# Expert layers: one product for rows and logits, a choice of experts by comparisons, and weights as the stationary side of the first product

## The diff under test

Rows and logits come from one product per channel tile. Its moving side is the unit matrix with the gate table beside it; the tables and mh_w have their mean over the channels taken out once, in layer 1, so no correction by the mean follows. The two best experts are found by maxima and comparisons; shares are computed later, from the two best logits. In the loops VectorE copies the expert's first weights to a fixed buffer, these blocks of 128 x 128 are the stationary side, the transposed tokens (128 columns) move, and the hidden activations come out transposed, so that they are the stationary side of the second product without a transpose of their own. In layer 1 the second product follows one chunk behind the first instead of two. ScalarE's loop is unrolled.

```diff
+    behind = 1 if layer == 1 else 2
+    ahead_w = 1 if layer == 1 else 2
...
-    h = [hidden_bufs.take(inner * P) for _ in range(2)]
-    ht = [hidden_bufs.take(inner, P) for _ in range(2)]
+    ht = [hidden_bufs.take(inner, P) for _ in range(2 * behind)]
+    up_w = [hidden_bufs.take(CT, width) for _ in range(ahead_w)]
...
     def sync(sp):
         for u in range(UNITS):
-            if memory:
-                sp.wait_ge(moved.sem, moved(1))
-            else:
-                sp.wait_ge(rows_ready.sem, rows_ready(u + 1))
+            sp.wait_ge(rows_ready.sem, rows_ready(u + 1))
...
     def gpsimd(pool):
+        if layer != 1:
+            nc.gpsimd.tensor_copy(k.gate_first[:, 0:n], gate_w[:, 0, :])
+            nc.gpsimd.tensor_copy(k.gate_last[:, MOST - n:], gate_w[:, 1, :])
+            pool.drain().then_inc(gates_ready.sem, 1)
...
-        lag = DEPTH + 2
+        lag = DEPTH + behind
...
     def tensor(pe):
-        for ct in range(CT):
-            mm = nc.tensor.matmul(bank(7)[:, 0:n], k.ones, gate_w[:, ct, :], start=ct == 0, stop=ct == CT - 1)
-        if memory:
-            for ct in range(CT):
-                mm = nc.tensor.matmul(bank(5)[:, 0:CH], k.ones, k.mh_w[:, ct, :], start=ct == 0, stop=ct == CT - 1)
-        mm.then_inc(sums_psum.sem, 1)
+        if layer == 1:
+            for i, table in enumerate([*k.gates, k.mh_w]):
+                out = bank(i // 4 + 6)[:, i % 4 * MOST:i % 4 * MOST + table.shape[-1]]
+                for ct in range(CT):
+                    mm = nc.tensor.matmul(out, k.mean_m, table[:, ct, :], start=ct == 0, stop=ct == CT - 1)
+            mm.then_inc(sums_psum.sem, 1)
...
             for tt in range(TT):
-                for ct in range(CT):
-                    nc.tensor.transpose(row_psum(u, tt)[:, ct * P:(ct + 1) * P], k.X[:, ct, u * UNIT + tt * P:u * UNIT + (tt + 1) * P], ident)
-            for tt in range(TT):
                 t = u * TT + tt
-                x = k.X[:, :, t * P:(t + 1) * P]
-                for ct in range(CT):
-                    mm = nc.tensor.matmul(bank(6)[:, t * n:(t + 1) * n], x[:, ct], gate_w[:, ct, :], start=ct == 0, stop=ct == CT - 1)
+                out = bank(u % 2 * 4 + tt)
+                nc.tensor.matmul(out[:, 0:piece], k.X[:, 0, t * P:(t + 1) * P], gate_and_unit[:, MOST:MOST + piece], start=True, stop=False, skip_group_check=True)
+                mm = nc.tensor.matmul(out[:, P:P + piece], k.X[:, 1, t * P:(t + 1) * P], gate_and_unit[:, MOST - n:MOST + P], start=False, stop=True, skip_group_check=True)
             mm.then_inc(rows_psum.sem, 1)
...
+        pe.wait_ge(rows_ready.sem, rows_ready(UNITS))
         pe.wait_ge(mask_ready.sem, mask_ready(1))
...
         def step(j, q, at):
             s = q % 2
             if at < chunks:
-                e = expert(j)
                 pe.wait_ge(xct_ready.sem, xct_ready(j + 1))
-                if layer == 1 and at >= 1:
-                    pe.wait_ge(h_ready.sem, h_ready(j))
-                elif layer != 1 and at >= 2:
-                    pe.wait_ge(h_ready.sem, h_ready(j - 1))
-                if memory:
-                    for ct in range(CT):
-                        mm = nc.tensor.matmul(up_bank(s)[:, ct * 256:(ct + 1) * 256], xct[:, ct, :], w1[:, ct, bass.ds(e, 1), :], start=True, stop=True)
-                else:
-                    for b in range(up_banks):
-                        for ct in range(CT):
-                            mm = nc.tensor.matmul(up_bank(s)[:, b * 512:(b + 1) * 512], xct[:, ct, :], w1[:, ct, bass.ds(e, 1), b * 512:(b + 1) * 512], start=ct == 0, stop=ct == CT - 1)
+                pe.wait_ge(w_ready.sem, w_ready(j + 1))
+                if at >= 2:
+                    pe.wait_ge(ht_ready.sem, ht_ready(j - 1))
+                for f in range(blocks):
+                    for ct in ([f // 2] if memory else range(CT)):
+                        at_w = f % 2 if memory else f
+                        mm = nc.tensor.matmul(up_block(s, f), up_w[q % ahead_w][:, ct, at_w * P:(at_w + 1) * P], xct[:, ct, :], start=memory or ct == 0, stop=memory or ct == CT - 1)
                 mm.then_inc(up_done.sem, 1)
             if at + 1 < chunks:
                 turn_rows(j + 1, (q + 1) % DEPTH)
-            if 1 <= at <= chunks:
-                pe.wait_ge(h_ready.sem, h_ready(j))
-                if at >= 2:
-                    pe.wait_ge(ht_ready.sem, ht_ready(j - 1))
-                for f in range(inner):
-                    mm = nc.tensor.transpose(k.PS[:, 3 + f // 4, (f % 4) * P:(f % 4 + 1) * P], h[1 - s][:, f * P:(f + 1) * P], ident)
-                mm.then_inc(ht_psum.sem, 1)
-            if at >= 2:
-                e = expert(j - 2)
...
+            if at >= behind:
+                e = expert(j - behind)
...
     def vector(dve):
...
-        if not memory:
-            V.tensor_reduce(red, probs, AX.X, ALU.max)
...
-        for t in range(TILES):
-            V.max(top[:, t, :], probs[:, t, :])
-        dve.drain()
-        for t in range(TILES):
-            V.max_index(k.IDX[:, t, :], top[:, t, :], probs[:, t, :])
...
+        values = probs
+        for c, top in enumerate((best, second)):
+            V.tensor_reduce(top, values, AX.X, ALU.max)
+            dve.drain()
+            V.tensor_tensor(own[c], values, spread(top, 2, n), ALU.is_equal)
+            dve.drain()
+            V.tensor_tensor(own[c], own[c], spread(backwards, 1, TILES), ALU.mult)
+            dve.drain()
+            V.tensor_reduce(red, own[c], AX.X, ALU.max)
+            dve.drain()
+            V.tensor_tensor(own[c], spread(backwards, 1, TILES), spread(red, 2, n), ALU.is_equal)
+            dve.drain()
+            if c == 0:
+                V.scalar_tensor_tensor(prod, own0, -1e30, probs, ALU.mult, ALU.add)
+                dve.drain()
+                values = prod
...
-        if memory:
-            V.engine_nop().then_inc(shifted.sem, 1)
-            dve.wait_ge(rows_ready.sem, rows_ready(UNITS))
-            for t in range(TILES):
-                V.scalar_tensor_tensor(rows[:, t, :], query_sum, shift[:, t:t + 1], rows[:, t, :], ALU.mult, ALU.add)
-            dve.drain().then_inc(moved.sem, 1)
...
+        def bring_weights(j, q, first):
+            e = dve.value_load(k.EXPERT[0:1, bass.ds(j, 1)], min_val=0, max_val=n - 1)
+            if not first:
+                dve.wait_ge(up_done.sem, up_done(j - ahead_w + 1))
+            V.tensor_copy(up_w[q % ahead_w], w1[:, :, bass.ds(e, 1), :].rearrange("p t a f -> p t (a f)")).then_inc(w_ready.sem, 1)
...
         def step(j, q, at):
-            s = q % 2
             if at + 1 < chunks:
                 copy_in(j + 1)
-            if 1 <= at <= chunks:
-                copy_hidden(j - 1, 1 - s)
-            if at < chunks:
-                make_hidden(j, s)
-            if at >= 2:
-                copy_out(j - 2, (q - 2) % DEPTH, at < DEPTH + 2)
+            if at + ahead_w < chunks:
+                bring_weights(j + ahead_w, (q + ahead_w) % DEPTH, False)
+            if layer == 4 and at < chunks:
+                gate_hidden(j, q)
+            if at >= behind:
+                copy_out(j - behind, (q - behind) % DEPTH, at < DEPTH + behind)
...
     def scalar(act):
...
-        with act.Fori(0, chunks // 2) as i:
-            for s in range(2):
-                act_chunk(i * 2 + s, s)
+        for j in range(chunks):
+            out = ht[j % (2 * behind)]
...
```

More of the change, by code:

```diff
@@ L120, in __init__ @@
         self.XU = self.SQ[1]
-        self.WS = sb("WS", P, 9344)
-        self.IDX = sb("IDX", P, TILES, 8, dtype=U32)
+        self.WS = sb("WS", P, 9376)
+        self.IDX = sb("IDX", P, TT, 8, dtype=U32)
         self.PLACE = sb("PLACE", P, TILES * 4, dtype=I32)
@@ L127, in __init__ @@
         self.PS = ctx.enter_context(nc.psum_tensor("PS", [P, 8, 512], F32))
-        small = Carver(self.WS, 0, 9344)
-        self.ident, self.mean_m, self.ones, self.ltri = (small.take(P) for _ in range(4))
+        small = Carver(self.WS, 0, 9376)
+        self.gate_last = small.take(MOST)
+        self.ident = small.take(P)
+        self.gate_first = small.take(MOST)
+        self.mean_m, self.ones, self.ltri = (small.take(P) for _ in range(3))
         self.iota = small.take(PIX)
@@ L650, in layer_experts @@
     inner = {1: 8, 4: 2, 5: 4, 7: 4}[layer]
-    up_banks = hidden // 512
+    width = 256 if memory else hidden
+    blocks = 4 if memory else hidden // P
+    behind = 1 if layer == 1 else 2
+    ahead_w = 1 if layer == 1 else 2
     act_fn = {1: ACT.Gelu_apprx_tanh, 4: ACT.Gelu, 5: ACT.Silu, 7: ACT.Gelu}[layer]
@@ L670, in layer_experts @@
     rstd, shift = keep.take(TILES), keep.take(TILES)
-    gate_sum, counts, n_chunks, ends, first = (keep.take(n) for _ in range(5))
+    backwards, n_chunks, ends, first = (keep.take(n) for _ in range(4))
+    total, expo = keep.take(TILES), keep.take(TILES)
+    lifted = keep.take(TILES, n) if layer == 1 else None
     chunk_of = keep.take(TILES * 2)
@@ L676, in layer_experts @@
```

(125 more changed lines are left out.)

35 lines of the change are left out of this document (17 added, 18 removed).

## The program it belongs to

```python
# x: 2048 tokens of 256 channels; n = 8, 8, 8, 16 experts in layers 1, 4, 5, 7
rows = layernorm(x)                       # mean and variance over the 256 channels
logits = rows @ gate_w                    # 256 x n
probs = softmax(logits)                   # layer 7: sigmoid of the chosen logits, no softmax
share, chosen = top_k(probs, 2)           # layers 4 and 5: the two shares made to sum to 1
# layer 7 first projects: rows = rows @ mh_w
for e in (chosen[0], chosen[1]):          # for every token
    up = rows @ w1[e]                     # 256 x 1024 (layer 1), 512 (layers 4, 5), blocks for layer 7
    h = act(up + b1[e])                   # layer 4: act(first half) * second half; b1 only in layer 1
    x += share * (h @ w2[e] + b2[e])      # layer 7 projects the sum by mg_w; b2 only in layer 1
```

## Baseline

| | value |
|---|---|
| median of 3 runs | 2097.25 us (2097.19 to 2098.65) |
| time of the profiled execution | 2097.15 us |
| its span in the profile | 2095.3 us |
| TensorE busy, share of the span | 1584.9 us, 76% |
| TensorE weight loads | 1052.4 us, 50% |
| VectorE busy | 1007.1 us, 48% |
| ScalarE busy | 698.8 us, 33% |
| GpSimd busy | 328.0 us, 16% |
| mean granted TensorE clock | 0.835 |
| mean of one weight load for the second product (L864) | 191 ns |

### One profiled run, no edit

The page is one execution under the profiler, slowest core; times in us unless marked ns, Lnnn a source line. Parts: engine busy times, 40 slices in busy tenths (PEclk is TensorE's granted clock), DMA queues, the critical chain, the costliest instruction groups (busy, mean ns, idle before and its releaser), DMA issues.

```text
span 2095.3 us, 21760 instructions
## 1 busy us (share of the span) xinstructions
PE 1584.9 (76%) x6178; PEld 1052.4 (50%) x6179; DVE 1007.1 (48%) x1867; ACT 698.8 (33%) x1220; POOL 328.0 (16%) x384
## 2 busy tenths in 40 slices
PE   5877549999995788766677664896489964776894
PEld 2554445767673545433334224464457742365782
DVE  3233352222224546439999995444533343255552
ACT  2233322333333464243433412232223323112442
POOL 0000002222211000000000000463044400004660
PEclk9877559999997799877878876898589977867997
DMA  8000051110102000123333325124411120111223
GB/s 287 1 0 0 9 192 36 33 35 31 35 20 88 0 0 1 78 94 101 102 118 94 111 70 201 63 86 128 161 58 63 61 95 27 28 40 59 89 82 128
DMA packets 91429, 152.07 MB, mean 73 GB/s; under 512 B 22701, under 2 KB 70510, under 8 KB 90222
## 3 DMA queue, kind: packets, MB, share of 16 engines
q1 hardware_dynamic: 74062, 107.66, 15.5%
q0 software_dynamic: 15744, 43.01, 6.3%
q10 hardware_dynamic: 1568, 0.71, 0.1%
HBM read 116.45 MB, written 34.90 MB: 72 GB/s over the span
## 4 chain that ended last, share of the span: by engine, by line
PE 59%; DVE 19%; DVEq 7%; ACT 6%; DMA 3%; issue 3%; SPq 1%; ACTq 1%; POOL 0%; POOLq 0%
PE PS L843 13%; PE PS L864 11%; DVE W L2137 7%; DVEq L2135 4%; PE PS L852 4%; PE PS L464 3%; PE PS L203 3%; PE PS L839 3%; PE PS L1302 2%; PE PS L793 2%; PE PS L862 2%; PE PS L825 2%; PE PS L505 2%; DMA W<-rows_y 2%; DVE W L2131 1%
## 5 line engine op out<-in xcount | busy, mean ns | idle before, releaser
L756 POOL DMA_INDIRECT S<-rows_x,SOURCE x164 | 158.9, 969 | 1268.4 <-DVE SOURCE L1029 1198.4
L843 PE MATMUL PS<-W,S 128*128 x624 | 295.9, 608 | 6.4 <-DVE S L1034 3.6
L864 PE MATMUL PS<-W,S 128*128 x1092 | 254.9, 380 | 0.4 <-DVE S L1059 0.4
L2028 PE MATMUL PS<-W,WS 128*128 128x512 f32 x256 | 163.6, 798 | 94.0 <-DVE W L2140 94.0
L1034 DVE COPY S<-PS 128x256 f32<-128x256 f32 x164 | 69.6, 424 | 318.0 <-PE PS L825 318.0
L760 POOL DMA_INDIRECT rows_y<-S,TARGET x164 | 161.2, 983 | 379.5 <-DVE S L1057 226.8
L864 PEld LDWEIGHTS PS<-W,S 128*128 128x128 f32 x1092 | 198.8, 191 | 23.0 <-issue 1.0
L843 PEld LDWEIGHTS PS<-W,S 128*128 128x128 f32 x624 | 120.6, 195 | 111.3 <-issue 105.8
L1137 ACT ACTIVATE S<-PS 128x512 f32<-128x512 f32 (+1 forms) x125 | 66.3, 530 | 282.6 <-PE PS L843 199.4
L2028 PEld LDWEIGHTS PS<-W,WS 128*128 128x128 f32 x256 | 62.9, 258 | 186.7 <-DVE W L2140 111.1
L2137 DVE TENSOR_TENSOR_SCAN W<-W 128x2048 f32<-128x2048 f32 x32 | 141.6, 4424 | 2.4
(11 more groups left out here) (411 smaller groups left out, 2382.4 us busy)
## 6 DMA issues: line engine op xcount, KB each, us to landing
W<-in_w SPq DMA_DIRECT2D x2, 8192.0 KB, 25.1
W<-rows_y SPq DMA_DIRECT2D x32, 512.0 KB, 7.4
W<-in_w SPq DMA_DIRECT2D x4, 4096.0 KB, 13.0
W<-rows_bc SPq DMA_DIRECT2D x32, 512.0 KB, 5.0
WS<-rows_bc SPq DMA_DIRECT2D x32, 512.0 KB, 4.1
rows_x<-S SPq DMA_DIRECT2D x16, 512.0 KB, 5.8
W<-in_w SPq DMA_DIRECT2D x2, 2048.0 KB, 18.6
S<-rows_x,SOURCE POOLq DMA_INDIRECT x164, 2.8
```

Of the source, the lines that this page charges most:

```text
L756: pool.indirect_dma_start(xc[j % DEPTH], None, k.dram["rows_x"], bass.IndirectOffsetOnAxis(k.SOURCE[:, j:j + 1], 0)).then_inc(xc_loaded[j ...
L843: mm = nc.tensor.matmul(up_bank(s)[:, b * 512:(b + 1) * 512], xct[:, ct, :], w1[:, ct, bass.ds(e, 1), b * 512:(b + 1) * 512], start=ct == ...
L864: mm = nc.tensor.matmul(out[:, 0:CH], ht[s][:, f, :], w2[:, bass.ds(e, 1), f, :], start=f == 0, stop=f == inner - 1)
L2028: mm = nc.tensor.matmul(bank(ct), ident, h_all[g % 2][:, ct, n % group, :], start=False, stop=n == states - 1)
```

## Timing with the edit

New time over old: 0.9529, so faster.

| | before | after |
|---|---|---|
| median | 2097.22 us (4 runs, 2097.19 to 2098.65) | 1996.03 us (4 runs, 1991.59 to 2010.05) |
| ratio of the means, 4 runs before and 6 after | | 0.9529, 95% interval 0.9488 to 0.9571 |
| time of the profiled execution | 2097.15 us | 2010.05 us |
| its span | 2095.3 us | 2007.9 us |
| TensorE busy | 1584.9 us | 1497.2 us |

The change takes 101.2 us off the median. The profiled execution of the changed kernel is its longest one, and its layer 0, which the change doesn't touch, took 14.3 us longer than in the profile before. So the two profiles are compared stretch by stretch. In the table, "ahead" runs from the end of the last addition to x of the layer before to the start of the first gather; "loop" runs from there to the start of the loading of the results. All boundaries are read from the chain of waits.

The account below looks back on a forecast made before the run. TensorE was taken to set the pace in layers 1, 4 and 5, nearly so in 7; 34 + 8.5 + 17 + 22 + 32 less 6, about 108 us, plus 3 for the lag, gave about 1986 us, 8 in 10 between 1960 and 2018.

Parts of the forecast that it names:

- the short products: First product in the loops, 32 instructions of 128 columns for 8 of 512: not quite at the columns' pace, 6 us lost.
- Layer 1, forecast 34 us for the transposes: Layer 1's loop: transposing of the hidden activations goes, 0.87 us in each of 39 chunks, 34 us.
- Layer 4, forecast 8.5 us, and layer 5, 17 us: Loops of layers 4 and 5: transposes go, 0.22 and 0.44 us a chunk, 8.5 and 17 us.
- 3 us from the shorter lag in layer 1: Layer 1's loop: second product one chunk behind the first instead of two, 3 us gained.
- Layer 7, forecast 22 us: Layer 7's loop: from 2.93 to about 2.45 us a chunk with GpSimd's gather and scatter, 22 us over 47 chunks.
- Ahead of the loops, forecast 32 us: Before the loops of layers 1, 4, 5 and 7: about 35 us less, less 3 us for later shares.
- Rows and logits: Ahead of the loops of layers 1, 4 and 5: one product saves about 1.4 us in each of three units.
- the shorter choice: Ahead of the loops: choosing experts without the 2.27 us of index searches and their like, about 4 us a layer saved.
- centring the tables: Ahead of layer 1's loop: taking the mean out of the tables costs some 4 us.
- the correction of the rows and the store behind it: Ahead of layer 7's loop: correction goes, so the store of 5.49 us starts earlier, some 13 us in all.
- The weight copies fit behind TensorE: VectorE in the loops: copies of at most about 1 us, some 2.3 in layer 1, stay hidden; may disturb GpSimd.
- The way to end slower: Layers 1, 4, 5: 2496 short products at a load's 191 ns, not 108, add 207 us, about 2190 us; slower 0.04.

## Afterwards

### Why the prediction was right in the whole, and where its steps missed

The forecast was 1986 us, between 1960 and 2018; 1996.03 us was measured. The main cause of the 101 us is that TensorE no longer transposes the hidden activations in loops that it bounds: with as many transposes put back into the changed kernel, and nothing else, the loops of layers 1, 4 and 5 got 34.3, 8.3 and 16.5 us longer, 59.1 us in all. Another 36.9 us come from what stands ahead of the loops and 16.6 from the loop of layer 7, and the short products of the first three loops cost 10.1. That the total came within 10 us is in part luck, as misses cancel: layer 7 and the short products together brought 9.5 us less than forecast, and what stands ahead of the loops 4.9 us more.

- **Layer 1, forecast 34 us for the transposes.** Measured 34.3. It was computed as 39 chunks by 0.87 us of TensorE time, from a chain without a gap. The loop as a whole got 30.0 us shorter, since the first product's 32 short instructions take 3.57 us where 8 long ones took 3.43. By 39 chunks that is 5.5 us in layer 1 alone, where the forecast had 6 us for all layers. Layers 4 and 5 pay another 2.3 us each (1.78 against 1.72 us a chunk), so this term was 10.1 us.
- **Layer 4, forecast 8.5 us, and layer 5, 17 us.** With the transposes put back 8.3 and 16.5 us. The whole loops got 8.1 and 12.3 us shorter. In layer 4 the pace, from 3.02 to 2.87 us a chunk, gives only about 6 of the 8.1; the other 2 were gained before the fourth chunk, where TensorE's granted clock was 0.70 and before the change 0.63: the second chunk's first product took 2.13 instead of 3.77 us. Layer 5 had the opposite: in the kernels without weight copies and with SyncE's gathers in layer 7 its loop took 162.4 us, 14.2 less than before the change, and the granted clock of its first 19 us was 0.78 there and 0.66 in the profile of the changed kernel.
- **3 us from the shorter lag in layer 1.** Hardly found. Before the change layer 1's loop took 330.74 us. With the transposes put back it took 335.03, 4.3 more, and the short products alone explain 5.5. That leaves 1.2 us for the lag and everything else. A TensorE that is never idle has the same work to do whatever the lag; this is the likely reason, but no run changed the lag alone.
- **Layer 7, forecast 22 us because TensorE's work of a chunk falls from 2.6 to 1.9 us and GpSimd then sets 2.45 us.** Measured 16.6. GpSimd does set the pace, as forecast, but at 2.55 us: 0.97 and 0.99 us of issuing and two gaps of 0.30. With the gathers issued by SyncE the loop fell by a further 24.1 us to TensorE's 2.01 us a chunk. What the prediction had passed over is the gap in the old loop, 2.93 us a chunk against 2.62 of work, though it stood in the chain as "issue". It hangs on the expert's number that TensorE read ahead of the first product: the kernel before without that read and the address that hangs on it lost the gaps of 0.3 to 0.6 us and 0.2 us of the product, and its loop took 133.20 us, the changed kernel's 133.22. So this alone gives the whole gain of layer 7 with the transposes still there, and with the transposes put back the changed kernel's loop took only 0.3 us more. Whether leaving out the transposes alone would have been enough too was not tried; 2.93 less 0.44 us would be 2.49, an estimate, and that also is under GpSimd's 2.55.
- **Ahead of the loops, forecast 32 us.** Measured 36.9, by the traces. The kernel with the new part ahead and the old loops kept these stretches within 1.1 us of the changed kernel's, so this part stands by itself. The terms were sized wrongly. Rows and logits, forecast at 1.4 us in each of three units, saved 9.0 us in layer 5, as two of three units' products left the chain; the shorter choice, forecast at about 4 us, saved 2.6 there; the later shares cost 0.9 us there, about as forecast. In layer 1, where about 4 us were to be left, it was 2.0: centring the tables takes 7.0 us (from 273.51 to 280.53 us) where the old sums took 1.0, and 4 us were forecast for it. Layer 4 saved 3.9 us less than layer 5 (6.6 against 10.5). Of these, 2.8 us stood there before the change, as the granted clock under its first products was 1.00 (2.4 GHz) in layer 4 and 0.50 (1.2 GHz) in layer 5. The other 1.1 us are what is left of a wait of 2.2 us that was off the chain before: VectorE now reaches the tables before the rows are stored (7.92 us of the store on the chain). Layer 7 gave 17.7 us where 13 were forecast; the correction of the rows and the store behind it, 14.0 us of the chain before, are off the chain, as forecast.
- **The weight copies fit behind TensorE.** Nearly so: without them the loops were at most 2.1 us shorter. The prediction sized them by copies from PSUM, 1 us for 1024 columns, which was too much: from SBUF they take 694 ns. They do disturb GpSimd, as it warned: the gather takes 1.27 us instead of 0.97 in layer 4, where it has room, and on average 0.99 in layer 7, where it has none.
- **The way to end slower, short products held by their weight loads at 191 ns.** It didn't happen: the records of the loads have a mean of 192 ns while products follow each other in 111.6 ns. The Trainium skill, "TensorE: Matmul & The Clock Gate", section "Step-by-step: what each phase is for", says that weight loads are pulled ahead of matmuls in flight; the trace agrees by these two numbers.

### What to carry to other kernels

Where the chain of waits shows an engine without gaps, its instructions can be priced one by one, and 34 us forecast came out as 34.3; where it shows small gaps called "issue" every chunk, these are the first thing to explain, since here a single register read, with its address, was worth as much in layer 7 as all of the new loop. Before counting what one engine saves, sum up what the next one needs for each chunk, its gaps included: behind GpSimd's 2.55 us, 0.44 us a chunk of transposes put back into layer 7 cost 0.3 us in 47 chunks. And a profile should be compared by stretches, since an untouched layer alone differed by 14 us between the two profiles.

### What the runs showed of the hardware

- **VectorE's copies from SBUF to SBUF hold up GpSimd's DMA issues.** In the timeline of the changed kernel's layer 4 (start us, length us) a gather starts inside the weight copy and takes 1.27 us; with no copies in the kernel it takes 0.97 (971 ns on average). The scatter, which meets no such copy, keeps its 0.99.

```profile
1348.76 0.69 DVE L1045 COPY S<-W 128x1024 f32 x1 [0.43 <-issue]
1349.03 1.27 POOL L770 DMA_INDIRECT S<-rows_x,SOURCE  x1 [0.30 <-issue]
...
1350.60 1.00 POOL L774 DMA_INDIRECT rows_y<-S,TARGET  x1 [0.30 <-issue]
```

  The Trainium skill, "SBUF — State Buffer", section "SBUF: two separate sides", says that a float32 copy from SBUF to SBUF on VectorE takes a port pair that GpSimd shares, so that GpSimd can't write descriptors meanwhile. These runs agree, by 1267 ns with and 971 without. It cost no time in layer 4 (129.33 us in both kernels), where GpSimd's 2.86 us a chunk (1.27, 0.99 and two gaps of 0.30) just stay under TensorE's 2.87.
- **Copies from SBUF are faster than from PSUM.** 128x1024 float32 took 694 ns from SBUF (L1045 above) and 1214 ns from PSUM (L1039 of the kernel before).
- **A register read on TensorE's side, with the address that hangs on it, can be seen in the product behind it.** With both, in layer 7 of the kernel before, four instructions of 256 columns took 1.09 to 1.13 us and mostly followed a gap of 0.3 to 0.6 us; without them 0.92 us and, in the steady stretch, no gap. In layers 4 and 5 of the kernel before, with longer products, the same reads left no gap.
- **Layer 0, untouched, took 251.9 to 273.5 us in the eight profiles.** In the two extremes, both with the same layer 0, the mean granted clock from 95 to 250 us was 0.77 and 0.70; the same 32 small products mostly took 6.67 us in the slow one, where the fast one mostly needed 3.5 to 4.1. What decides it wasn't found; it is more than the difference between several of the kernels tried here.
